# A second buffer for the exponentials of one attention, and its scores one row ahead

### What does this kernel compute?

```python
h = _layernorm(x, axis=-1) * (1 + ca) + sa
x = x + ga * _L0_attn_ref(h, L0_attn_wq, L0_attn_wk, L0_attn_wv)

def _L0_attn_ref(x, wq, wk, wv):
    q = x @ wq.T
    k = x @ wk.T
    v = x @ wv.T
    scores = jnp.einsum('bqd,bkd->bqk', q, k) / np.sqrt(float(d))
    a = jax.nn.softmax(scores, axis=-2)
    a = jnp.triu(a)
    attn = jnp.swapaxes(a, -2, -1) @ v
    return attn
```

### What was edited?

For batch 0 (`deep = 2`) the exponentials and their transposed blocks of odd rows go into halves of `x[1]` instead of `E` and `ET`. The lane lists the scores, maximum, exponentials and mask of row j+1 ahead of the transposes, copies and product of row j. `exp0` and `turn_e_out` now depend on what was done two rows earlier. The load of batch 1 into `x[1]` waits for the last product of batch 0. The other batches keep one buffer and their order.

```diff
@@ -117,7 +117,7 @@
 
 def attention0_jobs(n):
 
-    jobs = [job("sp", "x_in", n, cost=3.7, lag=3.0 if n else 2.2, after=[("mod_store",)] * (n == 0) + [("sums_out", n - 1, 3), ("alpha", n - 1, 3)] * (n > 0) + [("base_out", n - 3)] * (n > 2)
+    jobs = [job("sp", "x_in", n, cost=3.7, lag=3.0 if n else 2.2, after=[("mod_store",)] * (n == 0) + [("sums_out", n - 1, 3), ("alpha", n - 1, 3)] * (n > 0) + [("mix0", 0, TT - 1)] * (n == 1) + [("base_out", n - 3)] * (n > 2)
                 + [("values", 2 * GROUPS * (n - 2) + GROUPS - 1)] * (n > 1))]
     for half in range(2):
         jobs.append(job("dve", "stats1", n, half, cost=1.5 + 0.7 * half, after=[("x_in", n) if n else ("x0_in",)]))
@@ -134,20 +134,31 @@
         jobs.append(job("act", "v0_out", n, f, cost=0.62, after=[("v0", n, f)] + [("sums", n - 1, 3)] * (n > 0),
                         frees=("v0", n, f)))
         jobs.append(job("pool", "gate_v", n, f, cost=1.45, after=[("v0_out", n, f)]))
-    for j in range(TT):
+    deep = 2 if n == 0 else 1
+
+    def rows(j):
+        old = j - deep
         jobs.append(job("pe", "score0", n, j, cost=3.42, after=[("qk0_out", n, 7)], kind="f32", banks="pair"))
         jobs.append(job("dve", "max0", n, j, cost=1.4, after=[("score0", n, j)]))
-        jobs.append(job("act", "exp0", n, j, cost=1.35, kind="exp", after=[("max0", n, j)] + [("mask0", n, j - 1)] * (j > 0)
-                        + [("turn_e", n, j - 1, (j - 1) // 4 * 4)] * (j > 0), frees=("score0", n, j)))
+        jobs.append(job("act", "exp0", n, j, cost=1.35, kind="exp", after=[("max0", n, j)] + [("mask0", n, old), ("turn_e", n, old, old // 4 * 4)] * (old >= 0),
+                        frees=("score0", n, j)))
         jobs.append(job("pool", "mask0", n, j, cost=0.5, after=[("exp0", n, j)]))
+
+    def mix(j):
         for k in range(0, j + 1, 4):
             m = min(4, j + 1 - k)
             jobs.append(job("pe", "turn_e", n, j, k, cost=0.112 * m, after=[("mask0", n, j)], kind="f32", banks="side"))
             jobs.append(job("act", "turn_e_out", n, j, k, cost=0.18 + 0.11 * m, after=[("turn_e", n, j, k)]
-                            + [("mix0", n, j - 1)] * (j > 0), frees=("turn_e", n, j, k)))
+                            + [("mix0", n, j - deep)] * (j >= deep), frees=("turn_e", n, j, k)))
         jobs.append(job("pe", "mix0", n, j, cost=0.43 * (j + 1), after=[("turn_e_out", n, j, j // 4 * 4), ("gate_v", n, 3)],
                         kind="f32", banks="side"))
         jobs.append(job("dve", "gated0", n, j, cost=1.25 + 0.7 * (j == TT - 1), after=[("mix0", n, j)], frees=("mix0", n, j)))
+
+    for j in range(TT + deep - 1):
+        if j < TT:
+            rows(j)
+        if j >= deep - 1:
+            mix(j - deep + 1)
     return jobs
 
 
@@ -785,6 +796,14 @@
 
         def flat(z):
             return z[:].rearrange("p t d -> p (t d)")
+
+        def weights_of(n, j):
+
+            return flat(x[1])[:, 0:T] if n == 0 and j % 2 else E[:]
+
+        def turned_of(n, j):
+
+            return flat(x[1])[:, T:2 * T].rearrange("p (i j) -> p i j", j=P) if n == 0 and j % 2 else ET[:]
 
         def wmod_piece(i):
             buf = (flat(x[1]), flat(h[1]), flat(v))[i // 2]
@@ -982,6 +1001,8 @@
                                          allow_slow_non_contiguous=True).then_inc(s_mod, 16)
 
                 if n:
+                    if n == 1:
+                        filled(sp, "mix0", 0, TT - 1)
                     if n > 2:
                         sp.wait_ge(s_bout, 16 * (n - 2))
                     if n > 1:
@@ -1210,7 +1231,7 @@
             def mask0(n, j):
 
                 read_of(pool, "score0", n, j)
-                blk = E[:, j * P:(j + 1) * P]
+                blk = weights_of(n, j)[:, j * P:(j + 1) * P]
                 pool.tensor_tensor(blk, blk, downto[:], ALU.mult).then_inc(s_masked, 1)
 
             def round_d(n, half):
@@ -1440,13 +1461,15 @@
             def exp0(n, j):
                 act.wait_ge(s_bias, TT * n + j + 1)
                 bank = filled(act, "score0", n, j)
-                act.activation(E[:], bank2(bank), ACT.Exp, bias=nb[:, j:j + 1], scale=SCALE0,
+                act.activation(weights_of(n, j), bank2(bank), ACT.Exp, bias=nb[:, j:j + 1], scale=SCALE0,
                                accum_out=rsum[:, j:j + 1]).then_inc(s_read["act"], 1)
 
             def turn_e_out(n, j, i0):
                 k = min(4, j + 1 - i0)
                 bank = filled(act, "turn_e", n, j, i0)
-                act.copy(ET[:, i0:i0 + k], ps[:, bank, 0:k * P].rearrange("p (i j) -> p i j", j=P))\
+                if n == 0 and j >= 2:
+                    filled(act, "mix0", n, j - 2)
+                act.copy(turned_of(n, j)[:, i0:i0 + k], ps[:, bank, 0:k * P].rearrange("p (i j) -> p i j", j=P))\
                    .then_inc(s_read["act"], 1)
 
             def silu(n, t):
@@ -2190,7 +2213,7 @@
                 pe.wait_ge(s_masked, TT * n + j + 1)
                 bank = empty("turn_e", n, j, i0)
                 for i in range(i0, min(i0 + 4, j + 1)):
-                    mm = pe.transpose(ps[:, bank, (i - i0) * P:(i - i0 + 1) * P], E[:, i * P:(i + 1) * P], ident[:])
+                    mm = pe.transpose(ps[:, bank, (i - i0) * P:(i - i0 + 1) * P], weights_of(n, j)[:, i * P:(i + 1) * P], ident[:])
                 mm.then_inc(s_full, 1)
 
             def mix0(n, j):
@@ -2198,7 +2221,7 @@
                 read_of(pe, "turn_e", n, j, j // 4 * 4)
                 bank = empty("mix0", n, j)
                 for i in range(j + 1):
-                    mm = pe.matmul(ps[:, bank, 0:D], ET[:, i], v0[:, i], start=(i == 0), stop=(i == j))
+                    mm = pe.matmul(ps[:, bank, 0:D], turned_of(n, j)[:, i], v0[:, i], start=(i == 0), stop=(i == j))
                 mm.then_inc(s_full, 1)
 
             def gate_or_up(m, name):
```

### Where does the old version spend its time?

How to read it: one execution, slowest core, us unless ns; L and a number is a source line. 1 busy time by engine, 2 the same in 40 slices (tenths; PEclk the granted TensorE clock), 3 DMA queues, 4 the chain that set the end, 5 groups by cost and what they waited for, 6 DMA issues and landing times.

```text
span 2986.1 us, 47745 instructions
## 1 busy us (share of the span) xinstructions
PE 2540.3 (85%) x15323; PEld 1542.1 (52%) x15324; DVE 1738.3 (58%) x3352; ACT 1284.2 (43%) x2961; POOL 797.5 (27%) x906
## 2 busy tenths in 40 slices
PE   5648699888999987899999589999668899689997
PEld 2335344355444544444455354444233578589996
DVE  5337545787764678666665777767446536223332
ACT  1211344544645553256544335554435573133332
POOL 2013411243300227423021641231420014512221
PEclk8769799898999998899999799999869999899998
DMA  8000401004310101323111032232052454466665
GB/s 212 1 0 1 136 22 32 13 22 127 116 44 22 44 21 64 93 75 101 28 35 29 26 110 44 75 95 44 30 190 72 127 142 147 110 189 179 179 186 153
DMA packets 189698, 249.04 MB, mean 83 GB/s; under 512 B 51242, under 2 KB 149354, under 8 KB 189290
## 3 DMA queue, kind: packets, MB, share of 16 engines
q1 hardware_dynamic: 173758, 227.44, 25.7%
q0 software_dynamic: 15728, 18.92, 3.7%
HBM read 167.04 MB, written 82.67 MB: 84 GB/s over the span
## 4 chain that ended last, share of the span: by engine, by line
PE 55%; DVE 12%; issue 12%; POOLq 6%; POOL 5%; DMA 3%; SPq 2%; ACT 2%; DVEq 2%; ACTq 0%
PE ps L2359 7%; PE ps L2337 7%; PE ps L2366 7%; DVE mcol L2003 6%; PE ps L2319 6%; PE ps L2289 6%; PE ps L2156 4%; PE ps L2185 4%; PE ps L2165 2%; PE ps L2201 2%; POOL xs_d L1321 2%; POOL mt_d L1322 2%; PE ps L2213 2%; PE ps L2233 1%; PE ps L2292 1%
## 5 line engine op out<-in xcount | busy, mean ns | idle before, releaser
L1500 ACT ACTIVATE er<-ps 128x512 f32<-128x512 f32 (+3 forms) x1536 | 659.9, 494 | 567.9 <-PE ps L2323 271.2
L2003 DVE TENSOR_REDUCE mcol<-ps 128x1 f32<-128x768 f32 (+6 forms) x704 | 692.5, 1026 | 239.2 <-PE ps L2292 230.1
L2319 PE MATMUL ps<-qs,ks 99*128 99x512 bf16 (+3 forms) x1536 | 428.8, 337 | 43.6 <-ACT er L1500 21.3
L2289 PE MATMUL ps<-ks,qs 96*128 96x512 bf16 (+3 forms) x1536 | 395.1, 340 | 78.0 <-DVE mcol L2003 59.8
L2337 PE MATMUL ps<-er,vg 128*32 128x512 f32 (+3 forms) x3072 | 330.9, 509 | 16.9 <-POOLq L1266 13.8
L2359 PE MATMUL ps<-xgT,w1c 128*128 128x128 f32 x2272 | 272.7, 279 | 19.5 <-DVE yo L1972 15.6
L2359 PEld LDWEIGHTS ps<-xgT,w1c 128*128 128x128 f32 x2272 | 265.8, 196 | 22.1 <-issue 20.1
L2319 PEld LDWEIGHTS ps<-qs,ks 99*128 99x128 bf16 x1536 | 146.0, 99 | 243.9 <-ACT er L1500 138.3
L2366 PE MATMUL ps<-W2s,midT 128*128 x1136 | 259.9, 383 | 9.4 <-ACT midT L1528 4.0
L2289 PEld LDWEIGHTS ps<-ks,qs 96*128 96x128 bf16 x1536 | 123.7, 99 | 274.3 <-DVE mcol L2003 173.9
L1333 POOL DMA_INDIRECT acc_d<-yo,mt_in x71 | 109.8, 1547 | 470.0 <-DVE yo L1975 446.7
(11 more groups left out here) (306 smaller groups left out, 3664.1 us busy)
## 6 DMA issues: line engine op xcount, KB each, us to landing
w1c<-in_W SPq DMA_DIRECT2D x71, 1024.0 KB
parts_d<-split_p SPq DMA_DIRECT2D x64, 384.0 KB, 2.4
qs<-parts_d SPq DMA_DIRECT2D x64, 384.0 KB, 5.5
ks<-parts_d SPq DMA_DIRECT2D x64, 384.0 KB, 6.4
parts_d<-split_p SPq DMA_DIRECT2D x64, 256.0 KB, 2.7
xg<-xs_d SPq DMA_DIRECT2D x71, 128.0 KB
parts_d<-split_p SPq DMA_DIRECT2D x64, 128.0 KB, 2.8
W2s<-in_W SPq DMA_DIRECT2D x8, 1024.0 KB, 11.3
```

What stands on the lines that cost most here:

```text
L1500: act.activation(er[:, piece % ER, off:], ps[:, bank, off:], ACT.Exp, scale=SCALE1).then_inc(s_read["act"], 1)
L2003: dve.reduce_max(units, part, AX.X, negate=True).then_inc(s_read["dve"], 1)
L2289: mm = pe.matmul(part, qs[slot][0:STACK, half, hh, qt % 4 * P:(qt % 4 + 1) * P], ks[slot][0:STACK, lo // BANK, hh, 0:n], start=True, stop= ...
L2319: mm = pe.matmul(ps[:, bank, off:], ks[slot][0:STACK + NPART, kt // 4, hh, kt % 4 * P:(kt % 4 + 1) * P], qs[slot][0:STACK + NPART, qc, hh, ...
```

### What were the times without the change?

| | |
|---|---|
| median of 3 runs | 2995.0 us |
| the profiled execution's own time | 2988.24 us |
| its span in the profile | 2986.1 us |
| mean granted TensorE clock, whole span | 0.924 |
| TensorE busy, whole span | 85% |
| TensorE busy, 100 to 125 / 125 to 150 / 150 to 175 us | 17.61 / 16.84 / 19.36 us of 25 |
| granted clock in these three | 0.77 / 0.77 / 0.76 |
| VectorE busy, 75 to 100 / 100 to 125 us | 18.48 / 5.95 us of 25 |

### What happened to the run time?

New time over old: 0.9894, so faster.

| | before | changed |
|---|---|---|
| median | 2995.59 us (2993.51 to 2997.63, 4 runs) | 2964.30 us (2955.74 to 2971.21, 4 runs) |
| ratio | | 0.9894, 95% interval 0.9867 to 0.9921 |
| profiled execution, own time / span | 2988.24 / 2986.1 us | 2963.17 / 2961.0 us |
| the eight rows: first maximum to the statistics after the last product | 107.4 us | 83.7 us |
| TensorE in them: busy / idle / granted clock | 72.6 / 34.8 us / 0.76 | 60.4 / 23.3 us / 0.86 |

The kernel is 31 us faster by the medians, 24 to 40 us by the interval. Of this the two traces show 25.1 us of span, and 23.7 us of that lies in the eight rows; what follows them is as long as before. The kernel before came out at a median of 2990.19 us (2982.94 to 2999.83) in 21 later runs beside the experiments; against that median the changed kernel's 2964.30 us is 25.9 us less.

The account below looks back on a forecast made before the run. Bound taken: batch 0's serial chain, no engine at its limit. Savings of 8 us (seven rows), about 6 (first row) and 2 to 3 (last product), less 3 for roundings, made about 14 us: 2981 us, range 2969 to 2990.

Parts of the forecast that it names:

- one serial chain: Batch 0's eight rows run alone, no engine at its limit, so time saved there reaches the end in full.
- The way to a slower kernel: Weight roundings delay the first rows and the later stages' build-time plan shifts, costing 10 us: 3003 us; slower 0.08.
- the gap from scores to product: In each row of batch 0, from 5.0 to 3.8 us, as mask and transpose leave the loop; about 1.2 us saved.
- The sum of the waits: Waits removed in batch 0's rows: 8 us in seven rows, about 6 in the first, less 3 for roundings.
- 8 us for seven rows: In seven rows of batch 0, about 1.2 us saved in each, 8 us together.
- 6 us for the first row: The first row's own wait, about 6 us, 5.2 of it before the transpose, disappears behind the next scores.
- weight roundings: VectorE's roundings until about 100 us, one piece of 2.28 us and its successor, can delay a maximum: 3 us lost in all.
- The clock: TensorE's clock in the eight rows stays low, 0.73 to 0.77, since a gap over 3 us remains in every row.
- the last product alone: Batch 0's last product, 5.37 us at a low clock, follows the one before closely and may save 2 to 3 us.
- up to 20 us: If TensorE's clock rose in the eight rows, products and scores would give up to 20 us more.

### Why was the prediction right and wrong?

**Direction: right.** It was forecast that the eight rows of batch 0 are one serial chain with nothing beside them, and that what is saved there reaches the end in full. The rows became 23.7 us shorter in the traces and the span 25.1 us; the work behind them took 2800.3 us before and 2799.6 us after. The kernel went from 2995.6 to 2964.3 us (24 to 40 us less; 25.9 us less than the median of 21 later runs of the kernel before), where 2981 us was forecast and 2969 the lowest. The way to a slower kernel, 3003 us by a shifted plan of the later stages, was not taken: in both traces TensorE, VectorE, ScalarE and GpSimd carry out the same work in the same order behind the rows. Its sum did not come out either, since a loss of 10 us leaves a gain of 14 a gain.

**What the change leaves in each row: right.** The forecast was that the product of a row still waits for the next row's scores, maximum and exponentials, since ScalarE works its list in order and the copies stand behind the exponentials; that the gap from scores to product shrinks from 5.0 to 3.8 us; and that about 1.2 us a row is saved. The gap before row 5's product is 3.6 us. In the round that holds this product, from one row's maximum to the next, the new order saved 1.39 us with TensorE's clock held full in both orders by added matmuls. With the copies put ahead of the exponentials, and nothing else changed, the gap fell to 1.4 us and the kernel to 2942 us.

**The sum of the waits: right in size, in part by luck.** 8 us for seven rows and 6 us for the first row, less 3 us for weight roundings that hold maxima up, made 11 us. TensorE's idle time in the rows fell from 34.8 to 23.3 us, 11.5 us. The parts were less right: the roundings held two maxima up by 4.8 us and not 3, while TensorE's idle time in the last row fell by 3.3 us (from 4.04 to 0.77), where 1.2 had been counted, because its exponentials and mask were done during the round before. These two misses offset each other.

**The clock: wrong, and this is the miss.** The forecast said that the granted clock would stay at 0.73 to 0.77, since a gap of over 3 us remains in every row, and allowed 2 to 3 us for the last product alone (it gave 1.7). The granted clock in the rows rose from 0.76 to 0.86, and the same 209 matmuls were busy for 60.4 us in place of 72.6: 12.3 us, five times the term. The step that failed is the inference from the gap to the clock. It went by the whole gap from scores to product, over 3 us, as if TensorE idled through it: the first 0.4 to 0.9 us of a later row's gap are its transposes, right behind the scores, and TensorE is then idle once, for 2.9 us, where it had been idle twice, for 3.3 and 0.7 us around the transposes. Which feature of the idle time let the clock rise is open: with the same wait of 2.9 us the granted clock was 0.83 from row 6's scores to row 5's product and 1.00 one row later.

**The main cause of the measured gain** is thus the new order on TensorE, by two effects of about equal size in the traces: 11.5 us less idle, and 12.3 us less for the same matmuls at the clock that rose with it, from 0.76 to 0.86. The second buffer is not a cause by itself: with it and the old order the kernel took 2991.2 us, before 2990.2 us. Whether the new order needs it was not run; by the new order's trace one buffer would have been free in time in every row. That filling TensorE's idle time raises the clock is shown by the old order with three useless matmuls put into each row's wait: no link of the chain went away, the clock rose to 0.98, the matmuls of the kernel proper fell from 72.6 to 51.5 us, the rows from 107.4 to 87.9 us, and the kernel from 2989.1 to 2974.8 us. The prediction itself had said what a higher clock would bring, up to 20 us (the filled waits gave 21), but counted none of it in the sum, and the range reached only 12 us below that.

The Trainium skill, in "TensorE: Matmul & The Clock Gate", under "Part 1: The HAM clock gate", describes half rate as the state at rest and activity as what releases it, with two levels, 1.2 and 2.4 GHz. The traces agree: before the change row 1's product ran at a granted clock of 0.50, the lower level, and took 0.51 us a record (2.05 us for 4); after it the last row's ran at 1.00, the upper level, and took 0.23 (3.69 us for 16). Before, the last row's ran at 0.68 on average and took 0.34 (5.37 us).

The remaining 6 us between the medians' 31 us and the traces' 25 us are not explained by any row; the kernel before alone scattered from 2983 to 3000 us over 21 runs.

### What carries over to other kernels?

In a serial stage where TensorE works in short bursts, count two prices for its idle time: the wait, and the low clock of the matmuls that follow; here they were about equal. Before counting what a second buffer frees, write down each engine's order: a copy queued behind the next row's exponentials kept 2.2 us in a row's gap, and moving it took the rows from 83.7 to 59.6 us, as much again as the whole change. Filling a wait with useless matmuls shows quickly what the clock is worth, but the filling has to be shorter than the wait also when it runs at a low clock: three matmuls that took 2.7 us at a granted clock of 1.00 took 5.1 us at 0.53.

### What did the runs show of the hardware that was not expected?

One fp32 matmul of 128x512 leaves two records and takes 0.88 us at a granted clock of 1.00 (six took 5.31 us), twice what was planned from the record's length. Work added to a waiting engine made a kernel faster: with six useless matmuls in each of eight rows, 42.7 us of TensorE's time, the kernel took 2978.9 us against 2990.2.
